# Two graph steps of a four-layer kernel: one block in Horner form, with a new split of the bisection

## The edit

The sum of both branches is written as X + R(X U1_0 + R(X U1_1)) + Xa1 U2_0 + A2(Xa1 U2_1). So X U1_0 and X U1_1 ("B") are made first, the two products with R follow on them, and Xa1 is multiplied by U2_0 and U2_1 ("uy", "ue") before the second attend; rows of R's product are no longer turned, nor those of the second attend. Norm phase and both steps become one block; every engine follows a written list of its own. Ten tiles of a step are bisected by VectorE, in batches of 4, 3, 2 and 1 tiles; six by ScalarE, in two lanes of three tiles, with Relu and Sign passes alone, while GpSimd does the column arithmetic between them and also adds rows (addy, addc, addf, addo) that come back from DRAM. W1 and W2 are multiplied ahead, so that queries and keys come from one product. Score products alternate between two halves of the partitions. The count of ones of `adj` moves into the attention phase of layer 1.

```diff
+ORDER = {
+    "PE": """
+scores:0.0 scores:0.1 scores:0.2 scores:0.3 scores:0.4 scores:0.5 B:0.0 B:1.0 B:0.1 B:1.1 B:0.2 B:1.2 B:0.3 B:1.3 B:0.4
...
+    "ACT": """
...
+S:0.0 Be:1.0 R:0.0 deg:0.6 Be:0.1 S:0.0 Be:1.1 R:0.0 Be:0.2 deg:0.7 Be:1.2 S:0.0 Be:0.3 R:0.0 S:0.0 Be:1.3 deg:0.8 Be:0.4
...
+xat:0.15 uye:0.14 kqe:0.15 uee:0.14 uye:0.15 exp:1.0 exp:1.1 R:1.0 S:1.0 exp:1.2 exp:1.3 R:1.0 S:1.0 exp:1.4 exp:1.5 R:1.0
...
+BATCHES = [[1, 2, 3, 4], [7, 8, 9], [11, 12], [15]]
+ACT_LANES = [[0, 6, 13], [5, 10, 14]]
...
 @block.gpsimd
+            for what, s, i, *rest in listed("POOL"):
...
+                elif what == "chain":
+                    pool.wait_ge(passed, pass_turn[s, i, k] + 1)
+                    chain(nc.gpsimd.tensor_scalar(lack[:, u:u + 1], balance[:, u:u + 1], float(N), at, ALU.add, ALU.mult))
+                    chain(nc.gpsimd.tensor_scalar(lack[:, u:u + 1], lack[:, u:u + 1], goal_2[:, u:u + 1], 0.5, ALU.add, ALU.mult))
+                    chain(nc.gpsimd.tensor_scalar(lack[:, u:u + 1], lack[:, u:u + 1], excess[:, u:u + 1], reached_by - missed_by,
+                                                  ALU.is_le, ALU.mult))
+                    if k + 1 < BISECT_STEPS:
+                        nc.gpsimd.tensor_scalar(at, lack[:, u:u + 1], missed_by, at, ALU.add, ALU.mult).then_inc(trial_set, 1)
...
+                elif what == "addy":
+                    nc.gpsimd.tensor_tensor(row, row, X[:, i, :], ALU.add).then_inc(y_added, 1)
+                else:
+                    m = adds[s, i, what]
+                    pool.wait_ge(in_loaded[m % 2], 16 * (m // 2 + 1))
...
+                    nc.gpsimd.tensor_tensor(sum_to, row, row_in[:, m % 2, :], ALU.add).then_inc(row_added, 1)
 @block.vector
...
+                elif what == "rnd":
+                    chain(nc.vector.tensor_scalar(trial[:, 0:w], floor[:, 0:w], up[k], None, ALU.mult))
+                    for m, tile in enumerate(tiles):
+                        row = prob[:, slot_of[s, tile], :]
+                        chain(nc.vector.scalar_tensor_tensor(out=junk[:, :], in0=row, scalar=trial[:, m:m + 1], in1=row,
+                                                             op0=ALU.is_ge, op1=ALU.mult, accum_out=mass[:, m:m + 1]))
+                    chain(nc.vector.tensor_tensor(met[:, 0:w], mass[:, 0:w], goal[:, 0:w], ALU.is_ge))
+                    chain(nc.vector.copy_predicated(floor[:, 0:w], met[:, 0:w], trial[:, 0:w]))
 @block.scalar
...
+                elif what in ("R", "S"):
+                    u, k = lane[s, i], steps.get((what, s, i), 0)
+                    act.wait_ge(trial_set, trial_turn[s, i, k] + 1)
+                    if m >= 2:
+                        act.wait_ge(passed, m - 1)
+                    nc.scalar.activation(junk_act[:, m % 2, :], prob[:, slot_of[s, i], :], ACT.Relu if what == "R" else ACT.Sign,
+                                         bias=neg_trial[:, u:u + 1],
+                                         accum_out=(excess if what == "R" else balance)[:, u:u + 1]).then_inc(passed, 1)
 @block.tensor
...
+                    for c in range(CH):
+                        half = slice((c % 2) * A, (c % 2 + 1) * A)
+                        mm = nc.tensor.matmul(L(i)[:, c * 512:(c + 1) * 512], q_tile[half, n % 2, :], KK[half, c * 512:(c + 1) * 512],
+                                              start=True, stop=True)
+                elif what == "B":
+                    for k in range(KT):
+                        mm = nc.tensor.matmul(bank, XT[:, k, i * P:(i + 1) * P], U[:, s, k, :], start=(k == 0), stop=(k == KT - 1))
+                elif what == "kq":
+                    for k in range(KT):
+                        mm = nc.tensor.matmul(bank[:, 0:P], w31[:, k, :], xaT(i)[:, k, :], start=(k == 0), stop=(k == KT - 1))
+                elif what in ("uy", "ue"):
+                    for k in range(KT):
+                        mm = nc.tensor.matmul(bank, xaT(i)[:, k, :], U[:, 0 if what == "uy" else 1, k, :], start=(k == 0), stop=(k == KT - 1))
...
-                elif what == "add":
-                    nc.tensor.matmul(ps[:, :], ident[:, :], before, start=True, stop=False)
-                    for k in range(KT):
-                        nc.tensor.matmul(ps[:, :], XfT[:, i % (2 * T), k, :], u1[:, k, :], start=False, stop=False)
-                    for k in range(KT):
-                        mm = nc.tensor.matmul(ps[:, :], XaT[:, k, t * P:(t + 1) * P], u2[:, k, :],
-                                              start=False, stop=(k == KT - 1))
...
 def attention_phase(...)
+                    nc.vector.tensor_scalar(void[:, :], adj_rows[:, i % 2, :], 1.0, 0.0, ALU.is_equal, ALU.add,
+                                            accum_out=ones_seen[:, i:i + 1]).then_inc(ones_counted, 1)
```

More of the change, by code:

```diff
@@ L82, in build @@
         ident = hold("ident", [P, P])
-        inv_degree, ones_seen = hold("inv_degree", [P, NT]), hold("ones_seen", [P, NT + 1])
         has_ones = hold("has_ones", [P, 1], I32)
[L85 to L93, removed]
+        used_sems = graph_phase(nc, io, ident, (y1_dram, y2_dram, b0_dram, c_dram, e_dram, q_dram, k_dram), y_dram, tiled)
         edge = hold("edge", [P, NT, N], U8)
@@ new lines @@
+chain:1.13 chain:1.14 addo:1.10 chain:1.13 chain:1.14 chain:1.13 chain:1.14 chain:1.13 chain:1.14 addo:1.11 chain:1.13
+chain:1.14 chain:1.13 addo:1.12 chain:1.14 chain:1.13 chain:1.14 chain:1.13 chain:1.14 chain:1.13 chain:1.14 chain:1.13
+chain:1.14 chain:1.13 chain:1.14 chain:1.14 chain:1.14 chain:1.14 chain:1.14 chain:1.14 addo:1.13 chain:1.14 chain:1.14
+addo:1.14 addo:1.15
+""",
+    "SP": """
+q:0.0 q:0.1 row:0.0 row:0.1 adj:0.0.0 adj:0.0.1 adj:0.0.2 row:0.2 q:0.2 row:0.3 q:0.3 row:0.4 q:0.4 row:0.5 q:0.5 q:0.6
@@ L180, in _ @@
+            for b in range(2):
+                sp.wait_ge(c_out[b], 16 * max(n for item, n in c_stored.items() if c_turn[item] % 2 == b))
+                sp.wait_ge(y_out[b], 16 * (len(y_turn) // 2))
         @block.gpsimd
         def _(pool):
+            chain = Chain(pool, pool_chain)
             make_identity(nc, pool, ident, id_made)
-            pool.wait_ge(ones_added, 1)
-            nc.gpsimd.partition_all_reduce(ones_all[:], ones_seen[:, NT:NT + 1], P,
-                                           bass.bass_isa.ReduceOp.add).then_inc(ones_spread, 1)
+            steps = {}
@@ new lines, in _ @@
+            for what, s, i, *rest in listed("POOL"):
+                n = s * NT + i
+                if what == "init":
+                    u = lane[s, i]
+                    pool.wait_ge(exp_done, n + 1)
+                    chain(nc.gpsimd.tensor_scalar(goal_2[:, u:u + 1], total[:, n:n + 1], 2 * TOP_P, None, ALU.mult))
+                    nc.gpsimd.tensor_scalar(neg_trial[:, u:u + 1], total[:, n:n + 1], -LEAST * up[0], None, ALU.mult).then_inc(trial_set, 1)
+                elif what == "chain":
+                    u, k = lane[s, i], steps.get((s, i), 0)
+                    steps[s, i] = k + 1
+                    reached_by = up[k + 1] if k + 1 < BISECT_STEPS else 1.0 - 2e-6
+                    missed_by = reached_by / up[k]
+                    at = neg_trial[:, u:u + 1]
+                    pool.wait_ge(passed, pass_turn[s, i, k] + 1)
[5 more added lines that the diff above has]
+                        nc.gpsimd.tensor_scalar(at, lack[:, u:u + 1], missed_by, at, ALU.add, ALU.mult).then_inc(trial_set, 1)
+                    else:
+                        chain(nc.gpsimd.tensor_scalar(at, lack[:, u:u + 1], missed_by, at, ALU.add, ALU.mult))
+                        nc.gpsimd.tensor_scalar(lane_floor[:, n:n + 1], at, -1.0, None, ALU.mult).then_inc(floor_set, 1)
+                elif what == "addy":
+                    row = y_row[:, y_turn["uye", 0, i] % 2, :]
+                    pool.wait_ge(s_emptied, s_turn["uy", 0, i] + 1)
+                    nc.gpsimd.tensor_tensor(row, row, X[:, i, :], ALU.add).then_inc(y_added, 1)
+                else:
+                    m = adds[s, i, what]
+                    pool.wait_ge(in_loaded[m % 2], 16 * (m // 2 + 1))
+                    if what == "addo":
+                        row = y_row[:, y_turn["xa", 1, i] % 2, :]
+                        pool.wait_ge(s_emptied, s_turn["mm", 1, i] + 1)
+                    else:
+                        row = c_row[:, c_turn["rele", s, i] % 2, :]
+                        pool.wait_ge(s_emptied, s_turn["rel", s, i] + 1)
+                    sum_to = row
+                    if what == "addc" and i >= STRAIGHT:
+                        pool.wait_ge(y_added, NT)
+                        pool.wait_ge(a_filled, NT)
+                        sum_to = C[:, i, :]
+                    nc.gpsimd.tensor_tensor(sum_to, row, row_in[:, m % 2, :], ALU.add).then_inc(row_added, 1)
@@ new lines, in _ @@
+            for what, s, i in listed("DVE"):
+                if what == "max":
+                    n = s * NT + i
+                    dve.wait_ge(scores_done, 2 * (n + 1))
```

(249 more changed lines are left out.)

869 lines of the change are left out of this document (424 added, 445 removed).

## What the kernel has to compute

```python
def _adj_from_feats(Xa, W1, W2, W3):        # a softmax cut to the fewest entries that hold 0.9 of a row
    logits = (Xa @ W1) @ W2 @ (Xa @ W3).T
    ...
def _L0_gnn_ref(X, S, ...):
    S = S + jnp.eye(n)
    R = S / jnp.clip(S.sum(axis=1, keepdims=True), 1e-12)
    Z, Xf, Xa = jnp.zeros_like(X), X, X
    for s in range(2):
        A = _adj_from_feats(Xa, W1, W2, W3)
        Xf = R @ Xf
        Xa = A @ Xa
        Z = Z + (Xf @ U1s[s] + Xa @ U2s[s])
    Y = X + Z
    ...                                      # layer norm of Y
h = relu(layernorm(x)); x = x + _L0_gnn_ref(h, adj, ...)
...                                          # layers 1, 2 and 3
```

## Baseline

| what | value |
|---|---|
| time, median of 3 runs | 3126.23 us (3124.27 to 3126.32) |
| profiled execution | 3126.06 us, span 3124.3 us |
| TensorE busy in the span | 2712.7 us (87%) |
| VectorE busy | 2196.4 us (70%) |
| ScalarE busy | 1500.9 us (48%) |
| GpSimd busy | 26.7 us (1%) |
| the five ScalarE operations on one column, L516 to L519 and L521, summed | 279.1 us |
| the count of ones in `adj`, L199 | 36.6 us on VectorE |

### One profiled run, no edit

How to read it: one execution, slowest core, us unless ns; L and a number is a source line. 1 busy time by engine, 2 the same in 40 slices (tenths; PEclk the granted TensorE clock), 3 DMA queues, 4 the chain that set the end, 5 groups by cost and what they waited for, 6 DMA issues and landing times. The chain is left out here.

```text
span 3124.3 us, 24386 instructions
## 1 busy us (share of the span) xinstructions
PE 2712.7 (87%) x8064; PEld 1168.3 (37%) x8064; DVE 2196.4 (70%) x2910; ACT 1500.9 (48%) x2375; POOL 26.7 (1%) x40
## 2 busy tenths in 40 slices
PE   5498799988779888998988786999999985799999
PEld 2143344444334333444433342444444442222224
DVE  5499899899980799898999835512223337789892
ACT  2588687778661677787876721211111111402202
POOL 0000000000000000000000000000000000000000
PEclk9598899999899888999988897999999997899999
DMA  3321110110001211110100005112232225110212
GB/s 152 153 66 51 36 32 29 33 32 16 7 7 46 92 45 33 35 33 29 41 19 14 21 10 161 54 40 69 80 121 94 81 83 207 55 38 32 62 34 75
DMA packets 123059, 181.11 MB, mean 58 GB/s; under 512 B 10776, under 2 KB 77208, under 8 KB 117432
## 3 DMA queue, kind: packets, MB, share of 16 engines
q1 hardware_dynamic: 122944, 179.62, 17.4%
HBM read 145.84 MB, written 33.75 MB: 57 GB/s over the span
## 5 line engine op out<-in xcount | busy, mean ns | idle before, releaser
L442 DVE SCALAR_TENSOR_TENSOR g_junk<-g_prob,g_trial 128x2048 uint8<-128x2048 f32 x504 | 1172.2, 2351 | 11.9
L658 PE MATMUL g_psum<-feat,g_PT 128*128 128x512 f32 x1024 | 487.7, 627 | 59.6 <-ACT g_PT L493 59.5
L634 PE MATMUL g_psum<-feat,g_adj_T 128*128 128x512 f32 x1024 | 451.7, 599 | 0.0
L515 ACT ACTIVATE g_junk_act<-g_prob,g_neg_trial 128x2048 uint8<-128x2048 f32 x168 | 336.6, 2004 | 5.4
L514 ACT ACTIVATE g_junk_act<-g_prob,g_neg_trial 128x2048 uint8<-128x2048 f32 x168 | 337.0, 2006 | 2.5
L1601 DVE SCALAR_TENSOR_TENSOR e_prob<-e_source,reach,edge 128x2048 f32<-128x2048 f32 (+1 forms) x160 | 298.6, 1921 | 42.4 <-PE e_acc L1632 14.6
L658 PEld LDWEIGHTS g_psum<-feat,g_PT 128*128 128x128 f32 x1024 | 197.7, 201 | 285.1 <-issue 216.5
L634 PEld LDWEIGHTS g_psum<-feat,g_adj_T 128*128 128x128 f32 x1024 | 198.1, 193 | 252.6 <-issue 244.2
L1632 PE MATMUL e_acc<-e_prob,Wh 128*64 128x512 f32 x1024 | 231.7, 602 | 18.0 <-ACT Wh L1521 17.0
L997 PE MATMUL t_psO<-V,t_PT 128*128 128x512 f32 x512 | 229.3, 596 | 4.7 <-ACT t_PT L946 4.7
L982 PE MATMUL t_psL<-kT,qT 128*128 128x512 f32 x512 | 224.2, 596 | 3.4 <-DVE t_score L908 2.4
(11 more groups left out here) (181 smaller groups left out, 2691.5 us busy)
## 6 DMA issues: line engine op xcount, KB each, us to landing
g_adj_T<-in_adj_t_dram SPq DMA_DIRECT2D x256, 128.0 KB, 2.4
a_adj_rows<-in_adj_dram SPq DMA_DIRECT2D x16, 1024.0 KB, 8.5
t_adj_rows<-in_adj_dram SPq DMA_DIRECT2D x16, 1024.0 KB, 8.1
t_adj_T<-in_adj_t_dram SPq DMA_DIRECT2D x16, 1024.0 KB, 6.0
y_scratch<-g_y_row SPq DMA_DIRECT2D x32, 256.0 KB, 2.0
e_source<-src SPq DMA_DIRECT2D x8, 1024.0 KB, 6.4
a_xin<-in_x_dram SPq DMA_DIRECT2D x4, 1024.0 KB, 9.1
g_u<-in_l_u_dram SPq DMA_DIRECT2D x4, 1024.0 KB, 11.8
```

The source lines that it names most:

```text
L442: link(nc.vector.scalar_tensor_tensor(out=junk[:, t % 2, :], in0=prob[:, slot, :], scalar=trial[:, t:t + 1], in1=prob[:, slot, :], op0=ALU ...
L515: chain(nc.scalar.activation(junk_act[:, :], p, ACT.Sign, bias=neg_trial[:, :], accum_out=balance[:, :]))
L634: mm = nc.tensor.matmul(ps[:, :], adj_T[:, n % RING, jj, :], Xf[:, j, :], start=False, stop=(j == NT - 1))
L658: mm = nc.tensor.matmul(ps[:, :], PT[:, nPT % 2, n * P:(n + 1) * P], Xa[:, j, :], start=(j == 0), stop=(j == NT - 1))
```

## Forecast, written ahead of the run

ScalarE and TensorE were to limit the first 1857 us, near 1400 us each; with ScalarE's waits these would end near 1600 us. So 3126 - 257, about 2870 us, stated as 2865 us for better overlap, range 2785 to 2955 us.

## Measured

New time over old: 1.0197, so slower.

The time went from 3125.48 us (median of 4 runs) to 3185.47 us (4 runs): the ratio is 1.0197, with a 95% interval of 1.0179 to 1.0214. The change made the kernel slower, by about 2%: clear of the noise of the runs, while the interval leaves open on which side of 2% it lies.

The account below looks back on a forecast made before the run.

Parts of the forecast that it names:

- TensorE about 1400 us forecast: First 1857 us: TensorE loses 192 transposes, 32 products, most separate projections and half the score products' time; about 1400 us remain.
- VectorE 1240: First 1857 us: VectorE loses 84 passes (204 us), about 60 us of small operations and the 37 us count; about 1240 remain.
- Halving the score products' cost: TensorE in the first 1857 us: perhaps half of the score products' 158 us would go.
- The later layers: The 1267 us after the first 1857 us: should stay as they were.
- the moved count: VectorE's 37 us count of ones: goes to a phase where VectorE mostly waits for TensorE.
- 257: First 1857 us: they would end near 1600 us, taking 257 us off 3126 us.
- 1420 us of work: ScalarE in the first 1857 us: passes 1110 us in place of 740, 279 us of column operations gone; about 1420 with gaps.
- start, handover, end: ScalarE's added time: about 55 us before its first exponential, 40 us at the handover between steps, 30 us behind the last mask.
- the lone lane: ScalarE's bisection in the first 1857 us: some 50 us where one lane alone waits for GpSimd.
- The prediction's case for slower: GpSimd's four chained operations and row adds cost ScalarE about 1.4 us more per round, 350 us of stalls; near 3170 us; chance 0.05.

## Afterwards

### Why the prediction was wrong

The prediction was 2865 us, faster by some 260 us; measured were 3185.47 us against 3125.48 us, a ratio of 1.0197 (1.0179 to 1.0214).

**Main cause.** GpSimd's small operations stood still while VectorE ran a pass with two tensor inputs. The change gives GpSimd four operations on one column in each of 252 rounds of ScalarE's bisection. Undisturbed one takes 0.26 to 0.28 us; their means were 0.77 to 1.01 us, and the four groups of the rounds 893.6 us where the same number at the least durations makes about 266. All of the excess lies in the 350 of 996 operations that began inside a two-input pass. ScalarE waited 418.3 us for the next trial. With VectorE's bisection pass reading one tensor (its comparison left out), all else unchanged and the pass as long as before to 2%, that wait was 76 us and the kernel took 2851.69 us: 334 us less. With the two-input pass kept but one GpSimd operation a round in place of four (the decision left out) it took 2855.3 us in its one timed execution.

The Trainium skill, page "SBUF — State Buffer", section "SBUF: two separate sides", says that VectorE and GpSimd share a pair of ports which is "an **exclusive lock**, not a bandwidth split": a VectorE operation with two SBUF inputs and a GpSimd operation that reads SBUF exclude each other, and the one that starts first has the pair for its whole instruction. The trace agrees: a GpSimd operation begun 0.27 us into such a pass ended 0.14 us after it, 2.22 us in all, while four in a row ran through a one-input pass of the same 2.35 us in 0.26 to 0.29 us each.

**The step that failed.** The prediction gave "some 50 us where one lane alone waits for GpSimd". That term was 418 us, 1.66 us for each of 252 rounds. The prediction took a GpSimd operation as cheap wherever the engine is idle, and the term rested on no row. The profile before had a row that spoke against it, although GpSimd was busy for only 26.7 us there. GpSimd copied the queries of each of 32 tiles (least, median and longest, in ns):

```profile
L403 POOL COPY g_q_tile<-qk x32: 287/293/2413, 119.8 to 1549.2; 64x128 f32<-64x128 f32 x32
```

One of these copies in the timeline, beside VectorE's pass (start, duration, engine):

```profile
420.28 2.35 DVE L442 SCALAR_TENSOR_TENSOR g_junk<-g_prob,g_trial 128x2048 uint8<-128x2048 f32 x1
...
420.52 2.25 POOL L403 COPY g_q_tile<-qk 64x128 f32<-64x128 f32 x1 [45.21 <-PE g_psum L619]
```

It began 0.24 us into a bisection pass and took 2.25 us. Of the 32 copies, the 14 that began inside such a pass took 0.29 to 2.41 us, 1.5 us at the median, and the 18 others 0.29 us each. So the hold could be read before the change. ScalarE's two lanes cover nearly all of one hold a round (41 us of waiting with one operation), but not those of a chain of four.

**What followed from it.** ScalarE and TensorE work their lists in order, so a late trial holds back the exponentials and copies behind it, and with them later scores. VectorE waited 337.5 us for scores and 182.7 us for the floors of ScalarE's tiles, against 121.6 and 119.3 us with the one-input pass. The sizes are measured; the path between is read from the lists. So VectorE lost 255 us of work (1543 to 1288) and the part still grew by 59 us. TensorE's granted clock was lower too, 0.88 of full speed in the mean up to layer 1's first norm against 0.93 with the one-input pass, and its same 3688 instructions took 1434 against 1360 us. It had about 500 us of idle time in that stretch, so this looks like a consequence of the waits; no run tested it alone.

**What held.** Busy times in the graph part: TensorE about 1400 us forecast, 1433 measured; VectorE 1240 and 1288. Halving the score products' cost came true, 158.4 to 73.7 us. The later layers were forecast to stay and did, the moved count included.

**Right in sum, in part by luck.** With the hold taken away by the one-input pass, layer 1's first norm started at 1607.5 us, 275 us ahead of the kernel before, where the prediction had 257. But that closeness comes from two misses that cancel. ScalarE was forecast at 1420 us of work, gaps between instructions included, and had 1273 us without them, with about 11 us in gaps under 0.5 us. For its waits the prediction added up 175 us (start, handover, end and the lone lane); its idle time up to that norm was 334 us. Start, handover and end measured 57, 47 and 38 us where 55, 40 and 30 stood, and the lone lane 76 us where 50 stood; most of the rest, 99 us, are waits for TensorE's products, which had no term.

**The other side, as forecast.** The prediction's case for slower was that GpSimd's four operations and row adds cost ScalarE "about 1.4 us more in each of the 252 rounds", with a chance of 0.05. That was the case that came, with the chain as its cause and not the row adds: with the adds cut to one column (the rest of the sums left out) the kernel took 3162.47 us in its one timed execution, only 23 us less. Its sum does not follow as worded: 350 us more than the forecast is about 3215 us, and its 3170 us come out only if the 350 us stand in place of the 50. The chance was far too small for a term that rested on no row.

**The alternative split.** With the arithmetic back on ScalarE and all else as changed the kernel took 3204.37 us: ScalarE worked 429 us more and no longer waited. So the move to GpSimd won 19 us of the 353 us (3204.37 - 2851.69) that lie between the arithmetic on ScalarE and a GpSimd that runs free.

### What to carry to other kernels

Before work goes to an idle GpSimd, look at what VectorE runs at that time: beside long passes with two tensor inputs a chain of small GpSimd operations pays for each of its members up to the rest of a pass. Count the operations of the chain, not their durations; fold them into fewer, or give VectorE a pass with one tensor input (2.35 us either way here). Both cures are shown here only by kernels that leave part of the arithmetic out; no run shows a whole kernel with either. A mean duration is no reading of such a group: least, median and longest of one line told the hold at a glance. That reading was there before the change too, on the few operations that GpSimd already had.

### What the runs showed of the hardware that was not expected

Among the passes of this kernel the hold goes by the number of tensor inputs and not by the length of the pass: passes of the same 2.35 us with one input let GpSimd through, and so did the maximum over a row of scores, of 2.29 us and with one input (38 operations on one column began inside one and took 0.21 to 0.28 us). In the kernel with one-input passes the mask, which kept two inputs, still held a GpSimd operation for 2.20 us.

It works in the other direction too, but seldom here. In the changed kernel 19 of VectorE's 420 two-input bisection passes took 2.8 to 3.5 us, 16 of them begun while GpSimd did an add over 512 columns (1.27 us each when undisturbed); with the adds cut to one column none took over 2.38 us. The mean fell from 2393 to 2353 ns, which makes 17 us over 420 passes. Whether these are most of the 23 us that this kernel won is not shown.

The score products of 64 rows kept TensorE busy for 1.24 us each before (158.4 us for 128) and for 0.58 us (73.7 us for 128) when successive ones used the two halves of the partitions in turn. A single instruction took 589 ns at the median in both kernels, so it is the overlap of successive ones that differs. No run changed this alone.
